# Last experts of a vision transformer tower: hidden rows regrouped by row tile, shared output released from the routed rows, one scaling moved to GpSimd

## The chip, the cores and the metric

One Trainium2 chip, all 8 NeuronCores. Each core computes 2 of the 16 images on its own, with the same program and no exchange between cores. The metric is the device time in microseconds of the slowest core. The kernel before takes 293.51 us (median of 3 runs, 292.76 to 294.22).

## The reference

The tower is: patch tokens, a linear attention, four transformer layers (two of them with eight experts), a softmax attention with shared keys, and a last feed-forward stage with a shared and eight routed experts. The change touches that last stage alone:

```python
h = h + _L1_ffn_ref(_layernorm(h, axis=-1), ...)

def _mlp(x, wfc, wproj):
    h = jnp.square(jax.nn.relu(x @ wfc))
    return h @ wproj
shared = _mlp(x, w_fc_sh, w_proj_sh)
xf = x.reshape(-1, Cx)                                   # 130 tokens per core, 192 wide
logits = xf.astype(jnp.float32) @ router_w.T
scores = jax.nn.sigmoid(logits)
_, idx = jax.lax.top_k(scores + balance_bias, K)         # K = 2 of E = 8
tw = jnp.take_along_axis(scores, idx, axis=-1)
tw = tw / (tw.sum(-1, keepdims=True) + 1e-20)
combine = (jax.nn.one_hot(idx, E, dtype=tw.dtype) * tw[..., None]).sum(1)
h = jnp.square(jax.nn.relu(jnp.einsum('nc,ech->neh', xf, w1)))   # 192 hidden rows each
y = jnp.einsum('neh,ehc->nec', h, w2)
routed = jnp.einsum('nec,ne->nc', y, combine)
return shared + routed.reshape(Bx, Tx, Cx)
```

## The kernel before

Activations are kept transposed: features on partitions, the core's T = 130 tokens in the free dimension. The 192 features stand as chunk 0 (128 rows) and chunk 1 (64 rows); chunk 1 of the activations is there twice, in rows 0 to 63 and again in rows 64 to 127, so that two matmuls of 64 rows each can use the two halves of the array at once. A weight that contracts over the 64 rows of chunk 1 of one expert lies in one half, that of its partner in the other. Every matmul in fp32 appears as two MATMUL instructions in the trace. All matmuls go through a helper, so they carry line L1237 (transposes of the combine weights: L1768).

Experts are held in pairs p = 0 to 3. Pair p has the hidden rows of experts 2p and 2p + 1 in three parts of T columns in PSUM bank p + 1: part 0 is the first 128 hidden rows of the first expert, part 1 the first 128 of the second, part 2 the last 64 of both, one above the other.

The order in the last stage is written out by hand, engine by engine, with semaphores between:

- TensorE: shared up projection into bank 0 (raises `r_up`), router logits, variance. Then the routed up projections in three loops: 12 matmuls over all 128 rows of chunk 0 (24 instructions); 8 matmuls 64x128 over chunk 1, for parts 0 and 1 (16 instructions); 8 matmuls 64x64, for part 2 (16 instructions, here the quadrant tiles). In the last two loops neighbours use opposite row halves and other banks (`TILES`), and at n = 4 and 6 TensorE waits on `r_tile`, so that no half writes a bank in which the other half may still be writing. Then, after `r_rel` 2 (ScalarE's first routed ReLU done) and `r_shared`, the shared down projection: chunk 0 into bank 0. Then, after `r_cw`, the transposes of the combine weights into bank 5. Then shared chunk 1 into bank 1, which is why it must wait for the ReLU that reads bank 1. Then, after `r_cws`, 12 spreads, which copy each expert's weight over 128 partitions into banks 6, 7, 2, 3 (`SPREAD_BANKS`; banks 2 and 3 wait for the second and third routed ReLU, `r_rel` 3 and 4). Then the routed down projection: chunk 0 of pairs 0 and 1 as `r_mul` comes, chunk 1 of all pairs after `r_mul` 4, chunk 0 of pairs 2 and 3, and the sum of the two halves of chunk 1.
- ScalarE (L843 to L850): 1/variance (`r_rs`), then ReLU (L848) and Square (L850) of bank 0 (shared), then of banks 1 to 4. The four routed ones all wait for `r_tile` 16, the end of both tile loops.
- VectorE (L1203 to L1231): the router chain (sigmoid, top two, weights, `r_cw`, L1204 to L1217), then the scaling of the shared squared rows (L1221, `r_shared`), the scaling of the transposed weights (L1223, `r_cws`), four products of squared rows and spread weights (L1227, `r_mul`), and the end.
- GpSimd has its last work in the attention ahead (L614). No DMA but the output's is issued in this stage.

The lines around the change in TensorE's order, as they stood:

```python
TILES = [(0, 0), (1, 1), (2, 0), (3, 1), (1, 0), (0, 1), (3, 0), (2, 1)]
for n, (p, k) in enumerate(TILES):
    if n in (4, 6):
        pe.wait_ge(r_tile, n - 2)
    mm(bank[:, p + 1, k * T:(k + 1) * T], pairs[p][rows[k], 2 * D:2 * D + D0], xc[rows[k], 1, :], False, False
       ).then_inc(r_tile, 1)
```

Of the kernel before, what the change touches and what calls it, by code (L numbers as in the profile page):

```python
# [17 lines left out]
ALU = mybir.AluOpType  # L18
# [8 lines left out]
T = IMAGES * N  # L27
D, D0, D1 = 192, 128, 64
# [3 lines left out]
HP = 32  # L32
# [5 lines left out]
LAYERS, E = 4, 8  # L38
# [101 lines left out]
def vit_tower(nc, a, out):  # L140
    ctx = ExitStack()
    with ctx:
# [3 lines left out]
        def sem(name):  # L146
            return ctx.enter_context(nc.semaphore(name))
# [9 lines left out]
        sel = sb("sel", [128, (E + E // 2) * 128])  # L157
# [8 lines left out]
        xc = sb("xc", [128, 2, T])  # L166
# [5 lines left out]
        rstd = sb("rstd", [128, T])  # L172
# [22 lines left out]
        cwT = sb("cwT", [128, T])  # L195
# [45 lines left out]
        r2 = part(128, E // 2 + 1, 3, T)  # L241
        rc = part(128, E // 2, 3, T)
# [107 lines left out]

        r_up, r_rel, r_sqr = sem("r_up"), sem("r_rel"), sem("r_sqr")
        r_log, r_col, r_exp, r_cw, r_cwt, r_cws = (sem(f"r_{x}") for x in ("log", "col", "exp", "cw", "cwt", "cws"))
        r_tile = sem("r_tile")
        r_bc, r_mul = sem("r_bc"), sem("r_mul")
        r_rs, r_shared = sem("r_rs"), sem("r_shared")
        r_res = sem("r_res")
# [3 lines left out]
        def over(x, n):  # L360
            return x.unsqueeze(1).broadcast_to([x.shape[0], n, x.shape[1]])
# [10 lines left out]
        DVE_UNITS = (BU - 1,)  # L372
        AHEAD = 3
        SPREAD_BANKS = (6, 7, 2, 3)
        GROUPS = [(i, g) for i in range(IMAGES) for g in range(NG)]

        def last_use(k):
# [140 lines left out]
        def _(pool):  # L518
# [90 lines left out]
            for u in range(BU):  # L609
# [3 lines left out]
                p, x = unit_and_sums(u)  # L613
                pool.tensor_tensor(p, p, x, ALU.mult).then_inc(b_nrm, 1)  # L614


        @block.scalar
        def _(act):
# [224 lines left out]
            wait(act, l_var, 3, 1)  # L843
            power_of(rstd[:, :], bank[:, 7, 0:T], -1.0, eps5[:, :], 1.0, r_rs)
            for p in range(E // 2 + 1):
                act.wait_ge(*((r_tile, 2 * E) if p else (r_up, 1)))
                n = 3 if p else 2
                act.activation(r2[:, p, 0:n, :], chunks(bank[:, p], n), ACT.Relu).then_inc(r_rel, 1)  # L848
                act.wait_ge(r_rel, p + 1)
                act.activation(r2[:, p, 0:n, :], r2[:, p, 0:n, :], ACT.Square).then_inc(r_sqr, 1)  # L850
# [4 lines left out]
        def _(dve):  # L855
# [352 lines left out]
            for place, m in enumerate((m1, m2)):  # L1208
                for i in range(IMAGES):
# [6 lines left out]
            step(dve.reciprocal(gw[:, :, 1:2], gw[:, :, 0:1]))  # L1216
            dve.tensor_tensor(cw_by_tile, m1[:, :, :].unsqueeze(2).broadcast_to([N, IMAGES, HG, E]),  # L1217
                              gw[:, :, 1:2].unsqueeze(2).broadcast_to([N, IMAGES, HG, E]), ALU.mult).then_inc(r_cw, 1)
            dve.wait_ge(r_sqr, 1)
            dve.wait_ge(r_rs, 1)  # L1220
            dve.tensor_tensor(r2[:, 0, 0:2, :], r2[:, 0, 0:2, :], over(rstd[:, :], 2), ALU.mult).then_inc(r_shared, 1)  # L1221
            dve.wait_ge(r_cwt, 1)
            dve.tensor_tensor(cwT[:, :], bank[:, 5, 256:256 + T], rstd[:, :], ALU.mult).then_inc(r_cws, 1)  # L1223
            for p in range(E // 2):
# [10 lines left out]
        def _(pe):  # L1235
            def mm(dst, lhs, rhs, start, stop):
                return pe.matmul(dst, lhs, rhs, start=start, stop=stop)  # L1237
# [6 lines left out]
            def chunk1(b, terms, start=True, stop=True, at=0):  # L1244

                for j, (w, x) in enumerate(terms):
                    half = (at + j) % 2
                    r = slice(half * D1, (half + 1) * D1)
                    last = mm(bank[r, b + 1, 0:T], w[:, D0:D], x, start and j < 2, stop and j >= len(terms) - 2)
                return last  # L1250
# [25 lines left out]
            def blocks(w, x, n):  # L1276

                return [(w[:, j * D:(j + 1) * D], x[:, j, :]) for j in range(n)]
# [462 lines left out]

            pairs = [loaded(pe, f"pair{p}") for p in range(E // 2)]
            rows = [slice(k * D1, (k + 1) * D1) for k in range(2)]
            for p, w in enumerate(pairs):
                for j in range(3):
                    mm(bank[:, p + 1, j * T:(j + 1) * T], w[:, j * D0:(j + 1) * D0], xc[:, 0, :], j == 0, False)

            TILES = [(0, 0), (1, 1), (2, 0), (3, 1), (1, 0), (0, 1), (3, 0), (2, 1)]
            for n, (p, k) in enumerate(TILES):
                if n in (4, 6):  # L1750

                    pe.wait_ge(r_tile, n - 2)
                mm(bank[:, p + 1, k * T:(k + 1) * T], pairs[p][rows[k], 2 * D:2 * D + D0], xc[rows[k], 1, :], False, False
                   ).then_inc(r_tile, 1)
            for n, (p, k) in enumerate(TILES):
                if n in (4, 6):
                    pe.wait_ge(r_tile, E + n - 2)
                last = mm(bank[rows[k], p + 1, 2 * T:3 * T], pairs[p][rows[k], 2 * D + D0:3 * D], xc[rows[k], 1, :], False, True)
                last.then_inc(r_tile, 1)

            w = loaded(pe, "shared")[:, 4 * D0:]
            shared = [(w[:, j * D:(j + 1) * D], r2[:, 0, j, :]) for j in range(2)]
            pe.wait_ge(r_rel, 2)
            pe.wait_ge(r_shared, 1)
            chunk0(0, shared, stop=False)
            pe.wait_ge(r_cw, 1)
            for i in range(IMAGES):
                last = pe.transpose(bank[:, 5, 256 + i * N:256 + (i + 1) * N], cw_wide[:, i, :], ident[0:N, 0:N])  # L1768
            last.then_inc(r_cwt, 1)
            chunk1(0, shared, stop=False)  # L1770
            pe.wait_ge(r_cws, 1)
            for j in range(3):
                for p in range(E // 2):
                    if p >= 2 and j == 0:

                        pe.wait_ge(r_rel, p + 1)
                    r, e = slice(p * HP, (p + 1) * HP), (2 * p, 2 * p + 1, E + p)[j]
                    last = mm(bank[:, SPREAD_BANKS[p], j * T:(j + 1) * T], sel[r, e * 128:(e + 1) * 128], cwT[r, :], True, True)
                    if j == 2:
                        last.then_inc(r_bc, 1)  # L1780
            terms = [blocks(w[:, 3 * D:], rc[:, p], 3) for p, w in enumerate(pairs)]
            for p in range(2):
                pe.wait_ge(r_mul, p + 1)
                chunk0(0, terms[p], start=False, stop=False)
# [102 lines left out]
```

## Time and profile before

| | us |
|---|---|
| median of 3 runs | 293.51 |
| lowest, highest | 292.76, 294.22 |
| profiled execution, its own time | 295.71 |
| its span, slowest core (4) | 294.1 |
| spans of the eight cores | 288.5 to 294.1 |
| TensorE busy on core 4 | 273.0 (93% of the span) |
| VectorE, ScalarE, GpSimd busy | 119.0, 112.9, 71.3 |

The profile is of one execution, on all cores; its page shows the slowest. Times in a timeline count from the start of that core's span, so the same instruction stands at different times on different cores. PE is TensorE's matmuls, PEld its weight loads, DVE VectorE, ACT ScalarE, POOL GpSimd. A busy TensorE is not one at its peak, since the ends of matmuls are modelled. The last stage covers about the last 20 us, which are slices 37 to 40 of the page's 40:

```profile
PE   7899998999798999999799989899998979999894
PEclk9999998999989999999999998999999999999969
```

### The profile page before, as it was taken

How to read it: one execution, taken by the hardware profiler on the slowest of the kernel's cores; microseconds unless marked ns; L12 is line 12 of the kernel's file. 1: busy time of each engine (PE TensorE's matmuls, PEld its weight loads, DVE VectorE, ACT ScalarE, POOL GpSimd, SP SyncE). 2: the span in 40 equal slices, each digit the busy share in tenths (PEclk: the TensorE clock that was granted, in tenths of full speed). 3: DMA queues.
4: the chain of work that ended last, by engine and by line, in shares of the span. 5: the costliest groups of instructions: out<-in, count | busy, mean ns of one | idle time of the engine just before them, and what ended most of it. 6: DMA issues, size and time to landing. Idle time of an engine off the chain costs nothing.

```text
span 294.1 us, 6998 instructions; the slowest of 8 cores (288.5 to 294.1 us)
## 1 busy us (share of the span) xinstructions
PE 273.0 (93%) x2454; PEld 237.2 (81%) x2454; DVE 119.0 (40%) x326; ACT 112.9 (38%) x367; POOL 71.3 (24%) x91
## 2 busy tenths in 40 slices
PE   7899998999798999999799989899998979999894
PEld 7788985988498999988498849899998846788774
DVE  2336267336734212214843583421221375442431
ACT  2234137322833232402742283323240448861340
POOL 8201125021501322201512150032224015520000
PEclk9999998999989999999999998999999999999969
DMA  6999999996307398784508640536700000000000
GB/s 152 262 276 213 269 247 288 367 299 224 130 1 244 86 217 287 194 289 168 211 6 264 213 167 10 155 73 151 217 3 2 0 0 2 1 3 0 2 0 16
DMA packets 29137, 41.98 MB, mean 143 GB/s; under 512 B 13520, under 2 KB 21392, under 8 KB 29104
## 3 DMA queue, kind: packets, MB, share of 16 engines
q1 hardware_dynamic: 28960, 41.34, 47.3%
q8 instruction: 21, 0.34, 0.5%
q10 hardware_dynamic: 144, 0.20, 0.2%
q14 instruction: 12, 0.10, 0.1%
HBM read 41.43 MB, written 0.10 MB: 141 GB/s over the span
## 4 chain that ended last, share of the span: by engine, by line
PE 76%; DVE 9%; issue 5%; ACT 4%; DMA 2%; POOL 1%; SPq 0%; DVEq 0%; ACTq 0%; POOLq 0%
PE bank L1237 73%; DMA ring<-in_weights 2%; DVE kz L1043 2%; ACT big L727 2%; DVE big L992 1%; PE bank L1440 1%; PE bank L1675 1%; POOL big L575 1%; DVE sm L1008 1%; DVE big L1050 1%; ACT big L815 1%; DVE v L1067 1%; DVE mx L999 1%; ACT big L722 1%; DVE mx L1163 0%
## 5 line engine op out<-in xcount | busy, mean ns | idle before, releaser
L1237 PE MATMUL bank<-big,ring 128*128 128x130 f32 (+1 forms) x640 | 68.4, 287 | 1.5 <-ACT big L848 0.8
L1237 PEld LDWEIGHTS bank<-big,ring 128*128 128x128 f32 (+1 forms) x640 | 62.0, 175 | 6.5 <-issue 5.1
L1237 PE MATMUL bank<-xn,ring 128*128 128x130 f32 (+1 forms) x384 | 35.2, 278 | 0.0
L1237 PEld LDWEIGHTS bank<-xn,ring 128*128 128x128 f32 (+1 forms) x384 | 33.4, 189 | 1.0
L600 POOL TENSOR_TENSOR big<-big 128x390 f32<-128x390 f32 x16 | 17.6, 1116 | 62.2 <-ACT big L788 31.8
L1237 PE MATMUL bank<-big,v 128*128 128x130 f32 (+1 forms) x168 | 28.5, 312 | 1.4 <-DVE big L1050 1.3
L1117 DVE TENSOR_TENSOR big<-big 128x390 f32<-128x390 f32 x16 | 12.1, 768 | 42.5 <-ACT big L788 35.7
L1237 PE MATMUL bank<-ug,ring 128*128 128x130 f32 (+1 forms) x288 | 28.7, 282 | 0.5 <-DVE ug L985 0.5
L788 ACT ACTIVATE big<-bank 128x390 f32<-128x390 f32 x32 | 13.7, 502 | 36.5 <-PE bank L1237 36.5
L1237 PEld LDWEIGHTS bank<-ug,ring 128*128 128x128 f32 (+1 forms) x288 | 25.7, 189 | 2.5 <-issue 1.5
L1237 PEld LDWEIGHTS bank<-big,v 128*128 128x128 f32 (+1 forms) x168 | 23.3, 196 | 2.9 <-issue 2.1
L553 POOL TENSOR_SCALAR ug_next<-uT,vec 128x130 f32<-128x130 f32 x14 | 8.4, 616 | 45.6 <-DVE ug L985 40.0
L1237 PE MATMUL bank<-mean_of 128*128 128x128 f32 x118 | 17.6, 298 | 1.6 <-DVE mean_half L865 1.6
L1237 PE MATMUL bank<-ring,ug 128*65 128x384 f32 (+1 forms) x64 | 17.6, 494 | 0.0
L1237 PEld LDWEIGHTS bank<-mean_of 128*128 128x128 f32 x118 | 15.9, 210 | 2.1 <-issue 2.1
L614 POOL TENSOR_TENSOR big<-big,sm 65x522 f32<-65x522 f32 x11 | 11.6, 1055 | 22.9 <-DVE sm L1174 22.9
L727 ACT ACTIVATE big<-big,mx 65x65 f32<-65x65 f32 x48 | 16.0, 335 | 2.0 <-DVE mx L999 2.0
L705 ACT ACTIVATE sq<-uT 128x130 f32<-128x130 f32 x16 | 4.8, 311 | 27.2 <-DVE uT L975 26.8
L1237 PEld LDWEIGHTS bank<-kz,qT 128*65 128x65 f32 x108 | 12.1, 137 | 3.9 <-issue 3.1
L1440 PEld LDWEIGHTS bank<-cst,big 65*65 65x65 f32 x96 | 8.9, 161 | 7.8 <-issue 7.8
L575 POOL TENSOR_TENSOR big<-big,sm 65x390 f32<-65x390 f32 x16 | 13.4, 834 | 5.4 <-DVE sm L1009 5.4
L1237 PE MATMUL bank<-kz,qT 128*65 128x130 f32 (+1 forms) x108 | 14.2, 287 | 0.4 <-DVE kz L940 0.2
(198 smaller groups left out, 381.4 us busy)
## 6 DMA issues: line engine op xcount, KB each, us to landing
ring<-in_weights SPq DMA_DIRECT2D x51, 576.0 KB, 5.9
ring<-in_weights SPq DMA_DIRECT2D x19, 384.0 KB, 6.5
ring<-in_weights SPq DMA_DIRECT2D x10, 64.0 KB, 4.6
ring<-in_weights SPq DMA_DIRECT2D x4, 128.0 KB, 4.5
ring<-in_weights SPq DMA_DIRECT2D x1, 480.0 KB, 6.7
ring<-in_weights SPq DMA_DIRECT2D x1, 292.0 KB, 2.9
ring<-in_weights SPq DMA_DIRECT2D x6, 48.0 KB, 3.5
ring<-in_weights SPq DMA_DIRECT2D x3, 96.0 KB, 2.8
```

Of the source, the lines that this page charges most:

```text
L553: pool.tensor_scalar(ug_next[:, c, :], uT[:, c, :], vecs(gain, 2 * layer + c), None, ALU.mult).then_inc(n_next.sem, 1)
L575: return pool.tensor_tensor(p, p, x[:, i, h * HB:(h + 1) * HB].unsqueeze(2).broadcast_to([N, HB, N]), op)
L600: pool.tensor_tensor(x, x, over(cwb[:, e, :], FH), ALU.mult).then_inc(e_mulp.sem, 1)
L614: pool.tensor_tensor(p, p, x, ALU.mult).then_inc(b_nrm, 1)
L705: act.activation(sq[:, c, :], uT[:, c, :], ACT.Square).then_inc(n_sq.sem, 1)
L722: act.activation(P[:, h, i, :], P[:, h, i, :], ACT.Exp).then_inc(p_exp.sem, 1)
L727: last = act.activation(p, p, ACT.Exp, bias=mx[:, i, k:k + 1], accum_out=sm[:, i, k:k + 1])
L788: act.activation(hid[:, slot(e), s * FH:(s + 1) * FH, :], chunks(bank[:, (0, 4)[e % 2] + s], FH), ACT.Gelu).then_inc(e_act.sem, 1)
L1043: last = dve.tensor_tensor(kz[r, h * FH:(h + 1) * FH, :, s * N:(s + 1) * N], src[r], x, ALU.mult)
L1117: dve.tensor_tensor(x, x, over(cwb[:, e, :], FH), ALU.mult).then_inc(e_muld.sem, 1)
L1237: return pe.matmul(dst, lhs, rhs, start=start, stop=stop)
L1440: last = pe.transpose(bank[0:N, u, k * N:(k + 1) * N], P[:, h, i, k * N:(k + 1) * N], ident[0:N, 0:N])
```

## The change

It makes four edits, all in the last stage.

1. The hidden rows are regrouped (`HIDDEN`). Bank q + 1 now holds three parts from two pairs: for q = 0 and 1 the row half k = q of pairs 0 and 1, for q = 2 and 3 the same of pairs 2 and 3. The 64-row tiles of row half k then write parts 0 and 1 of banks 1 and 3 (k = 0) or 2 and 4 (k = 1) only. The waits on `r_tile` and the semaphore itself are gone. Part 2 of bank p + 1 is still written by both halves, into different partitions, now one right behind the other.
2. `r_up` is raised once more for each bank, and ScalarE waits for each bank on its own.
3. The shared chunk 0 no longer waits for `r_rel` 2; shared chunk 1, with that wait, stands behind the spreads.
4. The scaling of the shared squared rows is done by GpSimd, not by VectorE.

The spreads, the products and the down projection follow the new grouping, with the same number and shapes of instructions.

```diff
+        HIDDEN = [((p, k), (p + 1, k), (p + k, 2)) for p in range(0, E // 2, 2) for k in range(2)]
...
+            pool.wait_ge(r_sqr, 1)
+            pool.wait_ge(r_rs, 1)
+            pool.tensor_tensor(r2[:, 0, 0:2, :], r2[:, 0, 0:2, :], over(rstd[:, :], 2), ALU.mult).then_inc(r_shared, 1)
...
-                act.wait_ge(*((r_tile, 2 * E) if p else (r_up, 1)))
+                act.wait_ge(r_up, p + 1)
...
-            dve.wait_ge(r_sqr, 1)
             dve.wait_ge(r_rs, 1)
-            dve.tensor_tensor(r2[:, 0, 0:2, :], r2[:, 0, 0:2, :], over(rstd[:, :], 2), ALU.mult).then_inc(r_shared, 1)
...
-            for p, w in enumerate(pairs):
-                for j in range(3):
-                    mm(bank[:, p + 1, j * T:(j + 1) * T], w[:, j * D0:(j + 1) * D0], xc[:, 0, :], j == 0, False)
-
-            TILES = [(0, 0), (1, 1), (2, 0), (3, 1), (1, 0), (0, 1), (3, 0), (2, 1)]
-            for n, (p, k) in enumerate(TILES):
-                if n in (4, 6):
-
-                    pe.wait_ge(r_tile, n - 2)
-                mm(bank[:, p + 1, k * T:(k + 1) * T], pairs[p][rows[k], 2 * D:2 * D + D0], xc[rows[k], 1, :], False, False
-                   ).then_inc(r_tile, 1)
-            for n, (p, k) in enumerate(TILES):
-                if n in (4, 6):
-                    pe.wait_ge(r_tile, E + n - 2)
-                last = mm(bank[rows[k], p + 1, 2 * T:3 * T], pairs[p][rows[k], 2 * D + D0:3 * D], xc[rows[k], 1, :], False, True)
-                last.then_inc(r_tile, 1)
+            for q, of in enumerate(HIDDEN):
+                for j, (p, part) in enumerate(of):
+                    mm(bank[:, q + 1, j * T:(j + 1) * T], pairs[p][:, part * D0:(part + 1) * D0], xc[:, 0, :], j == 0, False)
+
+            for p in range(E // 2):
+                for k in range(2):
+                    mm(bank[:, p // 2 * 2 + k + 1, p % 2 * T:(p % 2 + 1) * T], pairs[p][rows[k], 2 * D:2 * D + D0], xc[rows[k], 1, :],
+                       False, False)
+            for p in range(E // 2):
+                for k in range(2):
+                    last = mm(bank[rows[k], p + 1, 2 * T:3 * T], pairs[p][rows[k], 2 * D + D0:3 * D], xc[rows[k], 1, :], False, True)
+                last.then_inc(r_up, 1)
...
-            pe.wait_ge(r_rel, 2)
             pe.wait_ge(r_shared, 1)
             chunk0(0, shared, stop=False)
             pe.wait_ge(r_cw, 1)
...
-            chunk1(0, shared, stop=False)
             pe.wait_ge(r_cws, 1)
             for j in range(3):
-                for p in range(E // 2):
-                    if p >= 2 and j == 0:
-
-                        pe.wait_ge(r_rel, p + 1)
-                    r, e = slice(p * HP, (p + 1) * HP), (2 * p, 2 * p + 1, E + p)[j]
-                    last = mm(bank[:, SPREAD_BANKS[p], j * T:(j + 1) * T], sel[r, e * 128:(e + 1) * 128], cwT[r, :], True, True)
+                for q, of in enumerate(HIDDEN):
+                    if q >= 2 and j == 0:
+
+                        pe.wait_ge(r_rel, q + 1)
+                    p, part = of[j]
+                    r, e = slice(q * HP, (q + 1) * HP), E + p if part == 2 else 2 * p + part
+                    last = mm(bank[:, SPREAD_BANKS[q], j * T:(j + 1) * T], sel[r, e * 128:(e + 1) * 128], cwT[r, :], True, True)
                     if j == 2:
                         last.then_inc(r_bc, 1)
-            terms = [blocks(w[:, 3 * D:], rc[:, p], 3) for p, w in enumerate(pairs)]
+            pe.wait_ge(r_rel, 2)
+            chunk1(0, shared, stop=False)
+            down = [w[:, 3 * D:] for w in pairs]
+            terms = [[(down[p][:, part * D:(part + 1) * D], rc[:, q, j, :]) for j, (p, part) in enumerate(of)]
+                     for q, of in enumerate(HIDDEN)]
```

## Rows read from the trace of the kernel before

**Rows 1.** Spans and mean granted clock: three of the eight cores.
```profile
core 1: 294.0 us, clock 0.971
...
core 4: 294.1 us, clock 0.971
...
core 6: 291.6 us, clock 0.987
```

**Rows 2.** Chain of waits of core 4, share of the span by engine.
```profile
PE 76%; DVE 9%; issue 5%; ACT 4%; DMA 2%; POOL 1%; SPq 0%; DVEq 0%; ACTq 0%; POOLq 0%
```

**Rows 3.** Core 4: two slices (stretch, busy per engine, granted clock, DMA), two timeline rows.
```profile
282.00:283.00 1.00, 0.68 (x10) 0.38 (x5) 0.57 (x2) 0.59 (x2) 0.00 (x0) 0.50 0.00 0
...
289.00:290.00 1.00, 1.00 (x12) 1.00 (x11) 0.01 (x1) 0.00 (x0) 0.00 (x0) 1.00 0.00 0
...
280.65 2.03 PE L1237 MATMUL bank<-cwT,sel 32*128 32x130 f32 x24 [0.18 <-DVE cwT L1223]
...
283.13 7.00 PE L1237 MATMUL bank<-big,ring 128*128 128x130 f32 x48 [0.45 <-DVE big L1227]
```

**Rows 4.** The same columns for core 1, 280 to 284 us.
```profile
280.00:284.00 4.00, 3.37 (x33) 2.75 (x33) 1.94 (x5) 2.37 (x6) 0.00 (x0) 0.67 0.00 0
```

**Rows 5.** Timeline of core 6: start, us, engine, line, operation, form, count, idle before.
```profile
272.59 5.38 PE L1237 MATMUL bank<-xc,ring 128*128 128x130 f32 x56
...
274.39 0.42 ACT L850 ACTIVATE big<-big 128x260 f32<-128x260 f32 x1
...
275.45 0.63 DVE L1210 SCALAR_TENSOR_TENSOR m<-iot,idf,lg 65x8 f32<-65x8 f32 x4
...
277.28 0.22 DVE L1217 TENSOR_TENSOR cw_wide<-m,gw 65x64 f32<-65x64 f32 x1
...
277.45 0.43 DVE L1221 TENSOR_TENSOR big<-big,rstd 128x260 f32<-128x260 f32 x1
278.08 0.50 ACT L848 ACTIVATE big<-bank 128x390 f32<-128x390 f32 x1 [3.27 <-PE bank L1237]
...
278.91 0.69 PE L1237 MATMUL bank<-big,ring 128*128 128x130 f32 x4 [0.94 <-ACT big L848]
...
279.44 0.28 PE L1768 MATMUL bank<-cst,cw_wide 65*128 65x65 f32 x2
...
279.65 0.44 PE L1237 MATMUL bank<-big,ring 128*64 128x130 f32 x4
...
280.10 0.48 ACT L848 ACTIVATE big<-bank 128x390 f32<-128x390 f32 x1
...
280.27 1.36 PE L1237 MATMUL bank<-cwT,sel 32*128 32x130 f32 x24 [0.17 <-DVE cwT L1223]
...
281.55 1.97 DVE L1227 TENSOR_TENSOR big<-big,bank 128x390 f32<-128x390 f32 x4 [1.43 <-PE bank L1237]
...
282.25 4.60 PE L1237 MATMUL bank<-big,ring 128*128 128x130 f32 x48 [0.63 <-DVE big L1227]
```

**Rows 6.** Timeline of core 6 in stretches of some 10 ns: instructions in flight there.
```profile
275.36 0.38 PE L1237 MATMUL bank<-xc,ring 64*128 64x130 f32 x2
...
276.04 0.38 PE L1237 MATMUL bank<-xc,ring 64*128 64x130 f32 x2
...
276.69 0.33 PE L1237 MATMUL bank<-xc,ring 64*64 64x130 f32 x2
...
276.85 0.50 PE L1237 MATMUL bank<-xc,ring 64*64 64x130 f32 x6
...
277.70 0.27 PE L1237 MATMUL bank<-xc,ring 64*64 64x130 f32 x1
...
280.73 0.39 PE L1237 MATMUL bank<-cwT,sel 32*128 32x130 f32 x4
```

**Rows 7.** GpSimd's and VectorE's products of one form on core 4: ns min/median/max, first and last.
```profile
L600 POOL TENSOR_TENSOR big<-big x16: 917/1143/1312, 100.1 to 219.4; 128x390 f32<-128x390 f32 x16
...
L1117 DVE TENSOR_TENSOR big<-big x16: 566/584/1284, 100.1 to 218.8; 128x390 f32<-128x390 f32 x16
```

More of the change, by code:

```diff
@@ L352, in vit_tower @@
         r_log, r_col, r_exp, r_cw, r_cwt, r_cws = (sem(f"r_{x}") for x in ("log", "col", "exp", "cw", "cwt", "cws"))
-        r_tile = sem("r_tile")
         r_bc, r_mul = sem("r_bc"), sem("r_mul")
```

## The prediction

> **What bounds the kernel now.** I read the list of cores first, because the time is that of the slowest core. Cores 1 and 4 stand at 294.0 and 294.1 us, core 6 at 291.6 us with a higher mean granted clock [rows 1]. The profiled execution took 295.71 us, so 1.6 us lie outside the span, and it is 2.2 us longer than the median of the three timed runs, 293.51 us. Then the chain of waits: it lies on TensorE for 76% of the span [rows 2]. Whatever the change moves is worth what it does to TensorE's last 20 us, where this stage stands; nothing ahead of the stage's first expert matmul is touched.
>
> In those 20 us the granted clock differs between cores. On core 4 it is 0.50 from 282 us on and 1.00 again by 289 us [rows 3]; core 1 has 0.67 on average over 280 to 284 us, and the six cores besides these two have 1.00 there (core 1's row is [rows 4]). The lower level is 1.2 of 2.4 GHz. So I cost the change on core 6, which is undisturbed, and price the clock apart.
>
> The timeline of core 6 [rows 5] is to be read as a relay. (1) TensorE issues 56 instructions (two for each matmul) for the routed up projections from 272.59 us. (2) ScalarE waits for all of them (3.27 us of idle time) and starts its first routed ReLU at 278.08. It then goes on without rest, ReLU and Square in turn, four tiles; from the first ReLU at 278.08 to the third at 280.10 it takes 2.02 us, 1.01 a tile. (3) TensorE stood still until that first ReLU had ended, 0.94 us, then issued the shared chunk 0 at 278.91, the transposes at 279.44 and the shared chunk 1 at 279.65, which hid behind VectorE's scaling of the transposed weights. (4) The spreads start at 280.27, but the fourth one must not write bank 3 before ScalarE's third routed ReLU has read it. That ReLU ends at 280.10 + 0.48 = 280.58, and the next four spread instructions start at 280.73 [rows 6]. (5) VectorE's four products start at 281.55 and end at 283.52, the 48 instructions of the down projection start at 282.25. Two chains are thus nearly tied at the spread: TensorE's own, and ScalarE's ReLUs.
>
> **The change part by part.**
>
> *No waits between the half-row tiles.* In the second loop of the old order two matmuls wait until the other row half has left their bank (n = 4 and 6). The usual step is 0.115 us per full instruction (24 from 272.59 to 275.36) and the same per pair of half-row ones. The fifth pair starts at 276.04, 0.68 us behind the first [rows 6]; four steps and 0.1 us of start-up would make 0.56, so this wait cost 0.12 us. The eight pairs take 1.33 us from 275.36 to 276.69, against 8 x 0.115 + 0.2 for start and change of form = 1.12. I take 0.20 us, between 0.12 (one wait seen) and 0.24 (two such). The regrouping makes row half k write only bank 1 or 3 (k = 0) and 2 or 4 (k = 1) there, so the waits have nothing left to guard. In the third loop I take the same for the end of the work, 0.17 to 0.20 us, not for its start. There both halves now write different partitions of one bank at once. The nearest row is the 128x64 down projection, whose halves also share a bank, and it is part of a stage that runs its 48 instructions in 4.60 us [rows 5], no slower than 48 half-paired ones allow (24 at 0.115 and 12 pairs at 0.115 make 4.1, with three form changes at 0.2). So I price the sharing at nothing; if it costs one more step per pair, the first release comes 0.1 us later and the last instruction 0.5 us later.
>
> *ScalarE is released tile by tile.* Before, it waits for all 16 quadrant instructions; the last starts at 277.70. Now it waits for the first matmul pair of the third loop, whose second instructions start at 276.85 [rows 6]. That is 0.85 us. Together with the 0.20 us of the loop ahead the first routed ReLU starts 1.05 us earlier, at 277.03. ScalarE has no other work there, its previous instruction, the Square of the shared rows, ends at 274.39 + 0.42 = 274.81 [rows 5]. The later ReLUs find their tile ready: one is due each 1.01 us, TensorE delivers one each 0.23 us. The third routed ReLU then ends at 279.53 and the fourth spread may start at 279.68.
>
> *Shared chunk 0 no longer waits for a routed ReLU.* TensorE's last quadrant instruction starts at 277.70 - 0.37 = 277.33; with one form change of 0.2 us chunk 0 starts at 277.53 in place of 278.91. From there to the spreads the chain is what it was, 280.27 - 278.91 = 1.36 us: chunk 0, transposes, VectorE's scaling, and chunk 1 hid behind that scaling. So the spreads could begin at 278.89, 1.38 us earlier. Their first three need banks 6, 7 and 2; bank 2 is read by the second routed ReLU, done at 277.03 + 1.01 + 0.48 = 278.52. The fourth waits until 279.68. So TensorE waits some 0.45 us there, ScalarE's chain is late next, and the gain is cut from 1.38 to 1.05 us.
>
> *Shared chunk 1 moved behind the spreads.* Its 0.44 us [rows 5] now stand where TensorE was idle anyway: from the end of the spreads to the first down projection it waited 0.62 us (280.27 + 1.36 = 281.63 to 282.25) for VectorE's first product. If this cover were gone it would cost 0.44 us plus a form change. Its new wait for two ReLU counts is met at 277.53, long before. What it leaves open is the stretch between the transposes and the spreads, where TensorE now idles about 0.55 us.
>
> *Products and down projection.* VectorE starts when the spread of the first tile is whole, 1.05 us earlier; the first tile's Square, which it also needs, is done when the next ReLU starts, 1.01 us behind 278.08, and moves by the same 1.05 us. The fourth product ends at 283.52, chunk 1 of the down projection starts after 12 x 0.115 = 1.4 us from 282.25, at 283.7. All of it shifts alike, the count and shape of instructions is unchanged.
>
> *Scaling of the shared rows on GpSimd.* VectorE loses an instruction of 0.43 us [rows 5] that stood behind the router chain, ahead of the work on the transposed weights. It was off the path there. GpSimd's cost by its nearest row: a 128x390 product takes between 0.92 and 1.31 us [rows 7], two thirds of that for 128x260 is 0.61 to 0.87 us. It can start when the Square of the shared rows is done (274.81) and ends by 275.8; TensorE asks for it at 277.53, so 1.7 us of cover. GpSimd has nothing else queued. What it can disturb is VectorE. A product of VectorE with the same operands takes 0.57 us alone and up to 1.28 us when a GpSimd product is running [rows 7], 0.72 us more. The router chain has such instructions at 275.45 (two SBUF operands, [rows 5]), just inside GpSimd's stretch, so up to 0.35 us could be added to it (275.45 to 275.8). The chain ends at 277.28 + 0.22 = 277.50, and the transposes need it at 277.53 + 0.53 = 278.06; and behind that stand the 0.45 us that TensorE waits for ScalarE. A delay of 0.35 us is therefore hidden, one over about 1.0 us is not.
>
> The Trainium skill, "SBUF — State Buffer", Who interferes with whom, says that a VectorE instruction with two SBUF inputs and a GpSimd instruction that reads SBUF exclude each other for the whole instruction, whichever starts first. It speaks against this part of the change; the pair of rows of 0.57 and 1.28 us agrees with it. By that rule the four small router instructions would stand until GpSimd is done, which is the delay worked out above.
>
> **Sum.** 0.20 + 0.85 = 1.05 us of ScalarE's start, nothing given back before the end. Bounds: 0.12 to 0.24 for the waits, minus 0.1 if the shared bank costs a step: 0.87 to 1.09 us, and down to 0.6 if the router delay is the largest one. Against the profiled execution 295.7 becomes 294.6; against the median, 293.5 - 1.05 = 292.5 us. That is 0.36%, and about 0.5% (1.5 us) is what a measurement of this kernel can tell from no change.
>
> **The rivals.**
>
> *The clock no longer falls.* TensorE's idle time before chunk 0 (0.94 us on core 6 [rows 5]) goes. The price of the fall: core 6 goes from its first spread through 48 instructions of down projection in 282.25 + 4.60 - 280.27 = 6.58 us [rows 5]; core 4 takes 283.13 + 7.00 - 280.65 = 9.48 us for the same [rows 3]; 2.9 us. In the profiled execution core 6 would then lead: 291.6 - 1.05 + 1.6 = 292.2, 3.5 us less. The median was 2.2 us below the profiled execution, so at most part is in it: between 290.3 and 292.5, I say 291.2 us. For it: cores 5 and 6 went through the same sequence without falling, so it is near the edge. Against: idle stretches of 0.55 us (behind the transposes), 0.45 us (before the fourth spread) and 0.2 us remain within 3 us, next to spreads that use 32 rows. Chance 0.22.
>
> *The clock falls on more cores.* The same remaining gaps stand closer together than before. Where the fall meets a core that is already slow, in more than half of the executions, the 2.9 us come on top of the median: 293.5 - 1.05 + 2.9 = 295.4 us at most, 295 with part of it; slower than before. It decides from the point at which the fall adds over 1.05 us to the slowest core's median. Chance 0.07.
>
> *GpSimd holds the router chain.* If the delay passes 1.0 us (a GpSimd instruction of twice the price above, or start-up after its pause), r_cw becomes the bound, and the gain shrinks to 0.5 us or less: 293.0 us. Chance 0.07.
>
> *The early release does nothing.* If the third loop's order makes the first tile complete only with the last, ScalarE starts 0.2 us earlier only: 293.3 us. Against it: the semaphore is raised by each pair. Chance 0.06.
>
> **How the numbers follow.** The forecast, 292.5 us, has 0.58; with it the range 291.8 to 293.2 of its bounds and of the median's own uncertainty (the three runs lie within 1.5 us). Eight in ten reaches to most of the averted fall and a little of the other side: 290.8 to 294.0 us. Faster by over 0.5% (under 292.04): the averted fall, 0.22, and some of the forecast's scatter, 0.08, makes 0.30. Slower by over 0.5%: 0.06. The rest, 0.64, is within.
>
> **What would show it.** In the profile after: ScalarE's idle time before the first routed ReLU is 3.27 - 1.05 = 2.2 us; chunk 0 has no gap of 0.9 us before it, and the spread has one of about 0.45 us inside it, ended by ScalarE; a GpSimd product of 0.6 to 0.9 us ends before the quadrant tiles do; chunk 1 lies between spreads and down projection; the stage from the first expert matmul to the last is 1.05 us shorter on a core at full clock. It is wrong if the spread is one piece, if the router chain ends over 0.5 us later, or if the granted clock of the last 10 us has changed on the slowest cores.

## The result and the profile after

The kernel after takes 292.81 us (median of 14 runs, 291.46 to 293.95). The kernel before, in 14 runs, takes 295.42 us; the three runs shown ahead of the prediction (293.51 us) were at its low end. The ratio is 0.9919, with a 95% interval of 0.9892 to 0.9946: 2.4 us faster. In a few executions the cores of one die, or of both, run at a lower granted clock and the time is longer; those stand in the medians, but not in the ratios nor in any average over cores below. The profiled execution took 293.41 us, its slowest span is 291.9 us. The time lies 0.3 us from the forecast of 292.5 us, but the change is over twice the 1.05 us that were worked out. So the forecast of the difference, "within 0.5%", failed, and the question is where the other 1.3 us are.

In all that follows "the stage" is the stretch from the first of the 56 up projection instructions to the first instruction that adds the halves at the end. Before it is 286.69 - 272.59 = 14.10 us on core 6, whose timeline has this row at its end, and 14.10 us on all six cores whose granted clock stays at 1.00 in it:

```profile
286.69 0.39 PE L1237 MATMUL bank<-half_y,cst 128*128 128x130 f32 x2
```

The timeline of core 6 after, columns as in [rows 5]:

```profile
272.15 4.97 PE L1241 MATMUL bank<-xc,ring 128*128 128x130 f32 x56
...
273.95 0.42 ACT L856 ACTIVATE big<-big 128x260 f32<-128x260 f32 x1
...
274.88 0.69 POOL L620 TENSOR_TENSOR big<-big,rstd 128x260 f32<-128x260 f32 x1 [14.01 <-ACT big L856]
275.01 0.99 DVE L1216 SCALAR_TENSOR_TENSOR m<-iot,idf,lg 65x8 f32<-65x8 f32 x4
...
276.56 0.50 ACT L854 ACTIVATE big<-bank 128x390 f32<-128x390 f32 x1 [2.19 <-PE bank L1241]
...
277.05 0.71 PE L1241 MATMUL bank<-big,ring 128*128 128x130 f32 x4
...
277.20 0.22 DVE L1223 TENSOR_TENSOR cw_wide<-m,gw 65x64 f32<-65x64 f32 x1
...
277.60 0.28 PE L1767 MATMUL bank<-cst,cw_wide 65*128 65x65 f32 x2
...
278.43 0.58 PE L1241 MATMUL bank<-cwT,sel 32*128 32x130 f32 x6 [0.55 <-DVE cwT L1227]
278.59 0.48 ACT L854 ACTIVATE big<-bank 128x390 f32<-128x390 f32 x1
...
279.21 0.90 PE L1241 MATMUL bank<-cwT,sel 32*128 32x130 f32 x18 [0.20 <-ACT big L854]
...
280.03 1.97 DVE L1231 TENSOR_TENSOR big<-big,bank 128x390 f32<-128x390 f32 x4 [1.75 <-PE bank L1241]
280.04 0.44 PE L1241 MATMUL bank<-big,ring 128*64 128x130 f32 x4
...
280.74 4.60 PE L1241 MATMUL bank<-big,ring 128*128 128x130 f32 x48 [0.26 <-DVE big L1231]
...
285.17 0.39 PE L1241 MATMUL bank<-half_y,cst 128*128 128x130 f32 x2
```

The stage is 285.17 - 272.15 = 13.02 us, 1.08 us less than before, and the relay runs as forecast: ScalarE idles 2.19 us instead of 3.27 before its first routed ReLU, chunk 0 follows the quadrant tiles without a gap, the spreads break after six instructions and go on when the third routed ReLU (278.59 + 0.48) is done. That alone would be 0.37% of the time.

The rest shows on other cores. Timeline and slices of core 7 after, the slowest; the columns of the slices as in [rows 3]:

```profile
282.00:283.00 1.00, 0.75 (x5) 0.74 (x4) 1.00 (x3) 0.24 (x1) 0.00 (x0) 0.66 0.00 0
283.00:284.00 1.00, 1.00 (x7) 1.00 (x6) 0.56 (x2) 0.00 (x0) 0.00 (x0) 0.50 0.00 0
...
285.00:286.00 1.00, 1.00 (x11) 0.88 (x12) 0.00 (x0) 0.00 (x0) 0.00 (x0) 0.63 0.00 0
286.00:287.00 1.00, 1.00 (x19) 0.82 (x16) 0.00 (x0) 0.00 (x0) 0.00 (x0) 1.00 0.08 16
...
282.29 6.21 PE L1241 MATMUL bank<-big,ring 128*128 128x130 f32 x48 [0.25 <-DVE big L1231]
```

The granted clock still falls to 0.50 on core 7 (and on core 0), but is back at 1.00 by 286 us, after some 3.4 us. Before, it lasted twice as long. Two more slices of core 4 before, beside those of [rows 3], show where it began and ended:

```profile
281.00:282.00 1.00, 1.00 (x21) 0.87 (x18) 0.00 (x0) 0.91 (x3) 0.00 (x0) 0.68 0.00 0
...
288.00:289.00 1.00, 1.00 (x13) 0.83 (x11) 0.28 (x1) 0.00 (x0) 0.00 (x0) 0.91 0.00 0
```

A mean of 0.68 means 0.50 for the last 0.64 us of the first slice, a mean of 0.91 means 0.50 for the first 0.18 us of the other, so core 4 was at the lower level from 281.36 to 288.18 us, 6.8 us. The down projection takes 6.21 us here, 4.60 us undisturbed, 7.00 us before. The whole stage takes 14.63 us on core 7 (14.64 on core 0), 1.61 us more than at full clock; before, it took 16.91 us on core 4 (16.92 on core 1), 2.81 us more. On the slowest core the difference of the two profiled executions in this stage is thus 16.91 - 14.63 = 2.28 us.

### The profile page after: what moved, and what is told of

Same layout as the page of the kernel before. It is cut to its first block, busy times and chain, and to the rows that moved or that the text cites. A ratio compares the mean times of both kernels' runs of the same rounds, so it can differ in the third digit from the quotient of the medians.

```text
span 291.9 us, 6995 instructions; the slowest of 8 cores (287.1 to 291.9 us)
## 1 busy us (share of the span) xinstructions
PE 271.4 (93%) x2454; PEld 236.2 (81%) x2454; DVE 119.0 (41%) x325; ACT 112.8 (39%) x367; POOL 71.7 (25%) x92
## 4 chain that ended last, share of the span: by engine, by line
PE 75%; DVE 9%; issue 5%; ACT 5%; DMA 3%; POOL 1%; SPq 0%; DVEq 0%; ACTq 0%; POOLq 0%
PE bank L1241 72%; DMA ring<-in_weights 3%; DVE kz L1049 2%; ACT big L733 2%; DVE big L998 2%; PE bank L1679 1%; PE bank L1444 1%; POOL big L577 1%; DVE sm L1014 1%; DVE big L1056 1%; ACT big L821 1%; DVE v L1073 1%; DVE mx L1005 1%; ACT big L728 1%; ACT big L854 1%
## 5 line engine op out<-in xcount | busy, mean ns | idle before, releaser
L1241 PE MATMUL bank<-big,v 128*128 128x130 f32 (+1 forms) x168 | 27.2, 303 | 1.6 <-DVE big L1056 1.5
L1241 PEld LDWEIGHTS bank<-big,v 128*128 128x128 f32 (+1 forms) x168 | 21.9, 185 | 3.1 <-issue 2.2
L1241 PE MATMUL bank<-mean_of 128*128 128x128 f32 x118 | 19.0, 314 | 1.6 <-DVE mean_half L871 1.6
L1241 PEld LDWEIGHTS bank<-mean_of 128*128 128x128 f32 x118 | 17.1, 224 | 2.1 <-issue 2.1
```

## The experiments

Each kernel ran on the chip beside the kernel before; a ratio is to that.

### What of the change carries the 1.08 us

**regroup_only.** Edits 1 and 2 alone. Against the kernel after:

```diff
+            pe.wait_ge(r_rel, 2)
             pe.wait_ge(r_shared, 1)
             chunk0(0, shared, stop=False)
...
+            chunk1(0, shared, stop=False)
             pe.wait_ge(r_cws, 1)
...
-            pe.wait_ge(r_rel, 2)
-            chunk1(0, shared, stop=False)
```

and the scaling of the shared rows back on VectorE.

> The kernel after without its edits 3 and 4: hidden rows regrouped and ScalarE released bank by bank, but the shared chunk 0 waits again for the first routed ReLU, shared chunk 1 stands again ahead of the spreads and VectorE scales the shared rows. Stage below means: from the first of the 56 up projection instructions to the final sum of halves, at full granted clock; it was 14.10 us before and 13.02 us after. My theory (ScalarE's ReLU chain is the bound, its start is all that counts): 13.0 to 13.15 us, chunk 0 about 0.5 us later than in the kernel after but the fourth spread at the same place. Rival (the release of the shared output carries the gain, the regrouping gives the removed waits alone): 13.8 us. Kernel time by mine 0.5% to 0.9% under the kernel before, by the rival 0.1 to 0.3%.

**shared_only.** The other half: edits 3 and 4 in the kernel before, with `TILES`, `r_tile` and the single release of ScalarE as they were.

> The kernel before with edits 3 and 4 alone: shared chunk 0 is not held by the routed ReLU, shared chunk 1 stands behind the spreads, GpSimd scales the shared rows; the grouping of the rows, the waits between the row halves and ScalarE's single release are as before. My theory (ScalarE binds): spreads start 1 us earlier, then wait about 1 us for the third routed ReLU inside, and the stage stays at 14.1 us; kernel time unchanged except by the clock. Rival (TensorE's own chain of shared output, transposes and spreads was the bound): 13.1 to 13.4 us. A second rival for the clock: with the idle time of 0.94 us ahead of chunk 0 cut up, the slowest core's granted clock improves and the time falls by 0.3% or more with the stage at full clock unchanged.

Timelines at full clock, core 4 of regroup_only, then core 4 of shared_only:

```profile
270.81 4.97 PE L1239 MATMUL bank<-xc,ring 128*128 128x130 f32 x56
275.22 0.49 ACT L850 ACTIVATE big<-bank 128x390 f32<-128x390 f32 x1 [2.20 <-PE bank L1239]
...
276.25 0.69 PE L1239 MATMUL bank<-big,ring 128*128 128x130 f32 x4 [0.47 <-DVE big L1223]
...
277.61 1.17 PE L1239 MATMUL bank<-cwT,sel 32*128 32x130 f32 x24 [0.18 <-DVE cwT L1225]
...
278.69 1.97 DVE L1229 TENSOR_TENSOR big<-big,bank 128x390 f32<-128x390 f32 x4 [1.23 <-PE bank L1239]
...
283.83 0.39 PE L1239 MATMUL bank<-half_y,cst 128*128 128x130 f32 x2
```

```profile
270.37 5.38 PE L1239 MATMUL bank<-xc,ring 128*128 128x130 f32 x56
275.68 0.71 PE L1239 MATMUL bank<-big,ring 128*128 128x130 f32 x4
...
277.06 0.89 PE L1239 MATMUL bank<-cwT,sel 32*128 32x130 f32 x6 [0.55 <-DVE cwT L1225]
...
277.88 0.48 ACT L852 ACTIVATE big<-bank 128x390 f32<-128x390 f32 x1
...
278.50 0.90 PE L1239 MATMUL bank<-cwT,sel 32*128 32x130 f32 x18 [0.55 <-ACT big L852]
...
284.46 0.39 PE L1239 MATMUL bank<-half_y,cst 128*128 128x130 f32 x2
```

regroup_only: stage 283.83 - 270.81 = 13.02 us, all of the gain; its spreads start 0.52 us later after the first up projection than in the kernel after (6.80 against 6.28 us), but VectorE's first product, which waits for them, starts at the same 7.88 us in both. Ratio 0.9893 (0.9859 to 0.9928), median 292.12 us. shared_only: stage 284.46 - 270.37 = 14.09 us, nothing gained, though its spreads start 0.99 us earlier than before (6.69 against 7.68 us behind the first up projection); they then wait for the ReLU that begins at 277.88. Ratio 0.9984 (0.9953 to 1.0015). ScalarE's chain is the bound, TensorE's own chain isn't. The second rival for shared_only, a better clock from the broken-up idle time, is not borne out: four of the eight cores of its profile have the low clock in the stage (15.37 us on two of them, 16.88 and 16.98 us on the other two).

regroup_only shows one thing more: none of its eight cores has the low clock in the stage, where two have it in the kernel after. Its median, 292.12 us, is 0.7 us below that of the kernel after. The two were not run side by side and the intervals of their ratios overlap, so it is not shown that it is faster; but nothing here shows that edits 3 and 4 gained anything in the change as made.

**one_release.** The kernel after, with ScalarE held until all four banks are done:

```diff
-                act.wait_ge(r_up, p + 1)
+                act.wait_ge(r_up, E // 2 + 1 if p else 1)
```

> The kernel after, but ScalarE waits for all four banks before its first routed ReLU, as before; grouping and order of the matmuls stay. It tells what of the 1.08 us is the early release and what the removed waits. My theory: the last quadrant instruction starts 0.67 us behind the one that released ScalarE in the kernel after, so the first routed ReLU starts 0.67 us later and the whole stage is 13.03 + 0.67 = 13.70 us; the removed waits and the order of the loops account for the other 0.40. Rival (the regrouping gains mainly by removing the waits): 13.1 to 13.3 us.

Timeline of its core 4:

```profile
271.77 4.97 PE L1241 MATMUL bank<-xc,ring 128*128 128x130 f32 x56
...
276.85 0.49 ACT L854 ACTIVATE big<-bank 128x390 f32<-128x390 f32 x1 [2.86 <-PE bank L1241]
...
285.46 0.39 PE L1241 MATMUL bank<-half_y,cst 128*128 128x130 f32 x2
```

The first routed ReLU starts 5.08 us behind the first up projection, 0.67 us later than in the kernel after, as expected. The stage takes 13.69 us on the seven cores at full clock and 16.54 us on core 1, where the clock fell. So the early release is worth 13.69 - 13.03 = 0.66 us and the order of the loops without waits 14.10 - 13.69 = 0.41 us. Its only execution took 293.7 us, that of the kernel before beside it 296.2 us.

### What the granted clock has to do with the rest

**before_warm.** The kernel before with dummy matmuls in two waits. `keep_warm(n, b)` issues n matmuls of 128 columns into bank b, whose result isn't used:

```diff
+            keep_warm(3, 6)
             pe.wait_ge(r_rel, 2)
             pe.wait_ge(r_shared, 1)
             chunk0(0, shared, stop=False)
...
+            keep_warm(1, 5)
             terms = [blocks(w[:, 3 * D:], rc[:, p], 3) for p, w in enumerate(pairs)]
```

> The kernel before with dummy matmuls in two of TensorE's waits and nothing else: three (six instructions, 0.7 us) before the wait for the first routed ReLU, one between spreads and down projection. They compute nothing that is used. The stage at full clock should be 14.1 to 14.3 us, no shorter than before. If the part of the gain beyond 1.1 us (measured 2.4) came from the granted clock, this kernel is faster than the kernel before by 0.8 to 1.6 us (0.3 to 0.5%) though its stage is not shorter, and no core in its profile shows 0.50 in the stage. If the clock has no part in it (the rest of the gain lies elsewhere), it is as fast as before or 0.1 us slower, within 0.1%.

Timeline of its core 4:

```profile
270.21 5.38 PE L1237 MATMUL bank<-xc,ring 128*128 128x130 f32 x56
275.53 0.94 PE L1237 MATMUL bank<-mean_of 128*128 128x128 f32 x6
...
276.45 0.69 PE L1237 MATMUL bank<-big,ring 128*128 128x130 f32 x4
...
284.31 0.39 PE L1237 MATMUL bank<-half_y,cst 128*128 128x130 f32 x2
```

The stage is 14.10 us, as before, on all eight cores: no core's clock falls in it. The median is 294.46 us beside 295.41; ratio 0.9972, interval 0.9943 to 1.0001. That is 0.8 us, the lower end of what the clock theory wants, and the interval just touches no change.

The spans and granted clocks that come with every execution say the same with more cores:

| kernel | executions | span of the slowest core, mean, us | its granted clock, mean | median span of the cores at 0.986 to 0.988, us |
|---|---|---|---|---|
| before | 20 | 293.55 | 0.9738 | 289.9 (57 cores) |
| shared_only | 10 | 293.43 | 0.9730 | 289.6 (19) |
| before_warm | 12 | 292.57 | 0.9785 | 289.85 (46) |
| after | 14 | 291.10 | 0.9791 | 288.6 (49) |
| regroup_only | 6 | 290.53 | 0.9810 | 288.7 (23) |

The two fallen cores of the profile before had a mean clock of 0.971. Of the 160 cores of these 20 executions of the kernel before, 20 had 0.973 or less; none of the 96 of before_warm had, and none of the 112 of the kernel after. Cores with the same clock can be compared directly (last column). So dummy matmuls shortened nothing but changed the clock, and took 1.0 us off the slowest core. The change took 2.45 us off, of which 1.3 us is there at equal clock. A core at 0.982 is 1.4 us longer than one at 0.988 (291.3 against 289.9 us before), so the slowest core's 0.0053 of clock is 0.0053 / 0.006 x 1.4 = 1.2 us, an estimate. The two make 2.5 us of 2.45. (The 0.2 us between 1.3 and the stage's 1.08 us stay open.)

**after_again** and **after_warm.** The kernel after once more, and the same with dummy matmuls in the three waits that it still has:

```diff
             last.then_inc(r_cwt, 1)
+            keep_warm(2, 6)
             pe.wait_ge(r_cws, 1)
...
                     if q >= 2 and j == 0:
+                        if q == 3:
+                            keep_warm(1, 5)
                         pe.wait_ge(r_rel, q + 1)
...
             chunk1(0, shared, stop=False)
+            keep_warm(1, 5)
```

> The kernel after, unchanged, on the chip and in the rounds of the kernels beside it. Both theories expect its stage (from the first of the 56 up projection instructions to the final sum of halves) at 13.03 us at full clock and its time 0.6 to 1.0% under the kernel before; it is here as the measure for the other three.

> The kernel after with dummy matmuls in the three waits it still has: two (four instructions) between the transposes and the spreads, one ahead of the fourth spread, one between shared chunk 1 and the down projection; their result isn't used. Stage at full clock 13.03 us, at most 0.1 more. If the clock still costs the kernel after something (two of the eight cores of its profile fell to 0.50 in the stage, 1.6 us each), no core of this profile falls in the stage and the time is 0.3 to 0.7 us under the kernel after. Rival (what is left of the clock's share is not in the slowest core often enough): within 0.2 us of it.

after_again: 292.96 us, ratio 0.9886 (0.9846 to 0.9925), stage 13.03 us, and 14.63 and 14.64 us on the two cores (1 and 3) where the clock fell. Timeline of core 3 of after_warm:

```profile
271.56 4.97 PE L1241 MATMUL bank<-xc,ring 128*128 128x130 f32 x56
...
284.75 0.39 PE L1241 MATMUL bank<-half_y,cst 128*128 128x130 f32 x2
```

No core's clock fell, but the dummy matmuls are in the way, the stage is 13.19 us instead of 13.03. The time is 292.97 us, ratio 0.9917 (0.9889 to 0.9945). Both my number for the time (0.3 to 0.7 us less) and the bound for the stage (0.1 us more) missed; the rival (within 0.2 us of the kernel after) held. What is left of the clock's part after the change, if anything, paid no more than the 0.16 us of hold-up.

### The next bound

**bank5** and **bank5_again.** The wait left inside the spreads is there only because the fourth spread is written into bank 3. Bank 5 is free by then, as VectorE has read the transposed weights out of it:

```diff
-        SPREAD_BANKS = (6, 7, 2, 3)
+        SPREAD_BANKS = (6, 7, 2, 5)
...
-                    if q >= 2 and j == 0:
+                    if q == 2 and j == 0:
                         pe.wait_ge(r_rel, q + 1)
```

> The kernel after with the fourth spread put into bank 5, which is free once VectorE has read the transposed weights, so that it no longer waits for the third routed ReLU to leave bank 3. My theory (that wait is the last bound of the stage after): the gap of some 0.45 us inside the spreads goes, all products and the down projection move up by it, stage 12.5 to 12.65 us, time 0.45 us (0.15%) under the kernel after. Rival (products wait for ScalarE's Squares, so that the wait only moves): stage 12.8 to 13.02 us, and the product of the fourth tile starts late, behind its Square.

> The kernel after with the fourth spread in bank 5, once more, now in the same rounds as the kernel after. Its stage was 12.43 us. My theory: all of the 0.60 us shows in the time, 0.2% under the kernel after or a little more. Rival (the slowest core is decided by the clock alone): no difference that the runs can tell, under 0.1%.

Timeline of core 4 of bank5:

```profile
271.81 4.97 PE L1241 MATMUL bank<-xc,ring 128*128 128x130 f32 x56
...
278.09 1.06 PE L1241 MATMUL bank<-cwT,sel 32*128 32x130 f32 x24 [0.55 <-DVE cwT L1227]
...
279.10 1.98 DVE L1231 TENSOR_TENSOR big<-big,bank 128x390 f32<-128x390 f32 x4 [1.16 <-PE bank L1241]
...
284.24 0.39 PE L1241 MATMUL bank<-half_y,cst 128*128 128x130 f32 x2
```

The spreads are one piece. The stage is 12.43 or 12.44 us on all eight cores of both profiles, 0.60 us under the kernel after; I had 0.38 to 0.53. The idle time that the profile shows between the two pieces was only 0.20 us, but from the start of the first spread to the end of the last, two pieces took 279.21 + 0.90 - 278.43 = 1.68 us and one takes 1.06 us, 0.62 us less. Times: 291.55 us, ratio 0.9884 (0.9844 to 0.9924), and 292.35 us, 0.9882 (0.9857 to 0.9907), the latter beside 292.96 us and 0.9886 of the kernel after. The 0.6 us show in the medians; the ratios' intervals can't tell them apart.

**bank5_dve.** bank5 with the scaling back on VectorE, behind the router chain:

```diff
-            pool.wait_ge(r_sqr, 1)
-            pool.wait_ge(r_rs, 1)
-            pool.tensor_tensor(r2[:, 0, 0:2, :], r2[:, 0, 0:2, :], over(rstd[:, :], 2), ALU.mult).then_inc(r_shared, 1)
...
+            dve.wait_ge(r_sqr, 1)
             dve.wait_ge(r_rs, 1)
+            dve.tensor_tensor(r2[:, 0, 0:2, :], r2[:, 0, 0:2, :], over(rstd[:, :], 2), ALU.mult).then_inc(r_shared, 1)
```

> The kernel after with the fourth spread in bank 5 and the scaling of the shared rows back on VectorE, behind the router chain. My theory: with ScalarE's wait out of the way TensorE's own chain binds, so what the scaling on GpSimd was worth nothing for before is worth here what chunk 0 starts later, 0.5 us: stage 12.43 + 0.5 = 12.9 to 12.95 us. Rival (chunk 0 is not on the path there either): 12.43 to 12.5 us.

Core 0 of it:

```profile
272.04 4.97 PE L1239 MATMUL bank<-xc,ring 128*128 128x130 f32 x56
...
277.48 0.69 PE L1239 MATMUL bank<-big,ring 128*128 128x130 f32 x4 [0.47 <-DVE big L1223]
...
278.84 1.06 PE L1239 MATMUL bank<-cwT,sel 32*128 32x130 f32 x24 [0.55 <-DVE cwT L1225]
...
284.99 0.39 PE L1239 MATMUL bank<-half_y,cst 128*128 128x130 f32 x2
```

Stage 12.95 us, 12.94 to 12.96 us on all eight cores. Chunk 0 waits 0.47 us for VectorE and everything behind it is 0.52 us later. Its only execution took 291.27 us, below the medians of bank5, so the 0.52 us is seen in the stage and not in the time. Edit 4 bought nothing in the change as made, and 0.52 us of the stage once ScalarE's wait was gone.

**bank5_warm.** bank5 with `keep_warm(2, 6)` between transposes and spreads.

> The last kernel (fourth spread in bank 5) with two dummy matmuls between the transposes and the spreads, whose result isn't used. Stage 12.43 us at full clock if they fit the wait of 0.55 us, up to 12.6 us if they hold up the spreads. Time: with the clock's remainder gone, 0.2 to 0.4 us under the kernel without them; if the clock no longer falls in the stage anyway, the same or up to 0.15 us more.

The four dummy instructions fit the wait: 12.43 or 12.44 us. Time 291.89 us, ratio 0.9875 (0.985 to 0.9899), the lowest of the four kernels of its rounds, with an interval that overlaps bank5's. The clock doesn't fall in the stage on any core of this profile, nor of the two of bank5, so by what I expected the time should have been the same or up to 0.15 us more; it was 0.46 us less in the medians, which the runs can't tell from none. bank5, with or without the dummies, is the version that I would keep.

## Why the prediction was right or wrong

- *The time.* That 292.81 us lies 0.3 us from the forecast of 292.5 is luck. The starting value, 293.51 us from three runs, was 1.9 us below the median of 14, and the gain of 1.05 us was 1.6 us below the difference of the medians (2.6 us); the two errors nearly cancel.
- *The stage at full clock.* 1.05 us forecast, 1.08 us measured (14.10 to 13.02). It is split between the two terms in another way: I gave 0.85 us to the early release and 0.20 us to the waits of the second loop. one_release gives 0.66 and 0.41 us: the first term was too large by 0.19 us and the second too small by 0.21 us. The likely reason, not tested by itself: of the 0.85 us, some 0.2 us were the waits of the third loop, which go whether ScalarE is released early or not.
- *The shared bank in the third loop* costs nothing that can be seen: the ReLU starts 4.41 us after the first up projection, where the sum had 4.44.
- *The wait inside the spreads.* The fourth spread was to start 279.68 - 278.89 = 0.79 us behind the first; it starts 0.78 us behind. The idle time shown there is 0.20 us, not the 0.45 us of the prediction, as the profile draws the first six instructions at 0.58 us.
- *GpSimd.* 0.69 us, inside 0.61 to 0.87. It delays the router chain as reckoned: the four instructions that took 0.63 us [rows 5] take 0.99 us, 0.36 us more, one of them 580 ns instead of 216. The chain ends at 277.42, the transposes start at 277.60. Hidden, as forecast, but with 0.2 us to spare. The Trainium skill, "SBUF — State Buffer", Who interferes with whom, says that a VectorE instruction with two SBUF inputs contends with a GpSimd instruction that reads SBUF. This trace agrees: the GpSimd product runs from 274.88 to 275.57, and the first router instruction, begun at 275.01, is the one of 580 ns and ends at 275.59. The rival built on a longer hold did not come.
- *Edits 3 and 4 worth nothing by themselves.* The prediction said that the release of the shared output is cut from 1.38 to 1.05 us by ScalarE's chain, and that VectorE's scaling was off the path. shared_only (14.09 us) and regroup_only (13.02 us) show it. That VectorE's scaling was off the path held only while ScalarE's chain was the later one (bank5_dve).
- *The step that failed* is the clock. I priced the fall rightly as a thing of the slowest core (2.9 us on core 4, measured again as 2.81 us for the stage), but made it a rival with a chance of 0.22, because the median of three runs lay 2.2 us under the profiled execution, from which I concluded that "at most part is in it". Over 14 runs the median was 295.42 us, 0.3 us below the profiled execution: the fall was in the typical execution. In 12 of the 20 executions of the kernel before in the table, the slowest core's clock was 0.971, that of the fallen cores. Two cores of eight had it in the profile, and the time is that of the slowest of eight. With the change it neither vanished, as the rival had it, nor stayed as it was, as the forecast had it: the cores that have it are slowed for some 3.4 us instead of 6.8, for 1.6 us instead of 2.8, and the slowest core's mean clock goes from 0.974 to 0.979. By the estimate above that is 1.2 us of the 1.4 us that were missing. The chances for the difference were wrong by it: 0.64 on "within 0.5%", and it was 0.81% faster.
- That the fall goes when two of TensorE's waits in this stage are filled is shown by before_warm, in its profile and in the clocks of its 96 cores, and less sharply by its times. What it is in the stage that brings the fall is not settled. The length of the idle stretches alone doesn't sort the kernels: shared_only, with none over 0.55 us, falls on four cores and the kernel after, with 0.55, 0.20 and 0.26 us, on two, while bank5_dve, with 0.47, 0.55 and 0.28 us, and regroup_only, with 0.47, 0.18 and 0.63 us, fall on none. So which of the edits shortened the fall is open as well.

## What to carry to other kernels

Find which of two nearly tied chains really ends last before moving work off the other: here moving the shared output and a VectorE instruction gained nothing alone, and the VectorE instruction's part was worth 0.52 us as soon as one bank number had removed the real wait. When the time is that of the slowest of eight cores, what happens to two cores in eight in a profile can well be in the median run; price it as a part of the forecast and don't weigh it by a median of three. A release that is raised tile by tile is worth the tiles it no longer waits for, less what the removed waits would have given anyway.

## What the hardware showed that I had not expected

TensorE's granted clock fell to 0.50 in a stage in which no idle stretch is longer than 0.94 us [rows 5] and TensorE counts as busy for most of the time (3.37 of the 4 us around the fall, [rows 4]). In shared_only it fell on four of eight cores with no idle stretch over 0.55 us. With six dummy instructions in one wait and two in another it fell on no core of that profile, and the stage was no longer for them (14.10 us). Nor did it fall on any core of regroup_only, which has no dummies.
